# A macaron block on five engines: another issue order for the first, the last and the steady items, another order of the loads, and epsilon added by a reduce

## The diff under test

Epsilon is written once into a third column of the mean and variance, and the variance plus epsilon is a sum over that pair. Each stage now names the items that it is issued for (of=...), so that items 0 and 1 and item 15 stand at other places in the lists than items 2 to 14; the lists of items 2 to 14 change too. The first loads go in another order, the embeddings in one transfer for each chunk, the copies of the keys move from ScalarE to VectorE, and the weights of query and key are folded later. The second half of item 15 has a bank of its own for the transposed weights and one for the output, and the last store is split in two. The diff, cut to its core (the orders of GpSimd and ScalarE before are in the kernel above):

```diff
-        stats = sb("stats", [P, N + B, NJ, 6]); mv = sb("mv", [P, N + B, NJ, 2])
-        vare = sb("vare", [P, N + B, 3])
+        stats = sb("stats", [P, N + B, NJ, 6]); mv = sb("mv", [P, N + B, NJ, 3])
+        vare = sb("vare", [P, N + B, NJ])
...
-        FIRST, LAST = -4, N + 4
+        FIRST, LAST, STEP = -1, 18, 1
...
-        FIRST_NORMS = [0], [1, 2, 3], [4, 5, 6, 7]
...
+        FIRST_NORMS = [0], [1], [2, 3], [4, 5, 6, 7]
...
+        def y_bank(n, j):
+            return fill_bank(UP, FC // 2 - 1, N - 1) if (n, j) == (N - 1, NJ - 1) else bank[Y]
+        def turn_bank(n, j):
+            return bank[AUX] if (n, j) == (N - 1, NJ - 1) else bank[ST]
...
-            for b in range(1, 4):
-                load_x(b)
+            load_x(1)
+            load("wg", wg[:, :], wg_d)
+            load("wu", wu[:, :], wu_d)
+            load("down", down[1:P, 0], down_d[0:P - 1])
+            for c in range(1, FC):
+                load("down", down[:, c], down_d[c * P - 1:(c + 1) * P - 1])
+            load("down", down[0:1, 0], down_d[NE - 1:NE])
             load("qk", qw[:, :], qw_d)
             load("qk", kw[:, :], kw_d)
+            load("others", wd[:, :, :], wd_d.rearrange("(c p) d -> p c d", p=P))
+            load("others", up[1:P, 0], up_d[0:P - 1])
+            for c in range(1, FC):
+                load("others", up[:, c], up_d[c * P - 1:(c + 1) * P - 1])
+            load("others", up[0:1, 0], up_d[NE - 1:NE])
+            load_x(2)
+            load_x(3)
+            load("others", vw[:, :], vw_d)
...
+            for j in range(NJ):
+                sp.wait_ge(s_res[j], N)
+                sp.dma_start(out_d[B - 1, j * P:(j + 1) * P], x3[:, B - 1, j]).then_inc(s_out, 16)
...
+                do(i, 2, pair_sums, 0, 1, of=range(2, 16))
+                do(i, 2, candidates, of=range(2, 16))
+                do(i, 3, add_two, 1, of=range(2, 15))
+                do(i, 2, shift_best, of=range(2, 16))
+                do(i, 3, add_third, 1, of=range(2, 15))
+                do(i, 2, pair_sums, 1, 0, of=range(2, 15))
...
+                do(i, 3, pair_sums, 0, 0, of=[0])
+                do(i, 3, pair_sums, 0, 1, of=[0])
+                do(i, 3, candidates, of=[0])
...
+                do(i, 2, pair_sums, 1, 1, of=range(1, 16))
+                do(i, 2, pair_sums, 1, 0, of=[15])
+                do(i, 2, add_two, 0, of=[15])
+                do(i, 2, add_third, 0, of=[15])
+                do(i, 2, add_two, 1, of=[15])
+                do(i, 2, add_third, 1, of=[15])
+                att(i, 4, att_inverse_deviation)
+                do(i, 2, add_two, 0, of=range(2, 15))
+                do(i, 2, add_third, 0, of=range(2, 15))
+                do(i, 1, pair_sums, 0, 0, of=range(2, 16))
...
+            act_.dma_start(x0[:, 0], x_d[0].rearrange("(j p) d -> p j d", p=P)).then_inc(s_x[0], 16)
             act_.dma_start(keys[:, 0], keys_d[:, :, 0].rearrange("h k n -> k h n")).then_inc(s_ld["keys"], 16)
-            act_.dma_start(x0[:, 0], x_d[0].rearrange("(j p) d -> p j d", p=P)).then_inc(s_x[0], 16)
+            nc.scalar.preload_act_table_set("natural_log_exp_and_others")
...
+                do(i, 2, pair_exp, 1, 0, of=range(2, 15))
+                do(i, 1, copy_sims, 1, of=range(2, 16))
+                do(i, 2, pair_exp, 1, 2, of=[1])
+                do(i, 2, pair_exp, 1, 3, of=[1])
+                att(i, 4, att_copy_hT)
+                do(i, 2, pair_exp, 1, 1, of=range(2, 15))
+                do(i, 2, pair_exp, 1, 2, of=range(2, 15))
+                do(i, 1, silu_down, 0, of=range(2, 16))
+                do(i, 1, silu_gate, 0, of=range(2, 16))
+                do(i, 1, silu_gate, 2, of=range(2, 16))
+                att(i, 4, copy_tv)
+                do(i, 1, silu_down, 2, of=range(2, 16))
+                do(i, 1, top_exp, of=range(2, 15))
+                do(i, 2, pair_exp, 1, 3, of=range(2, 15))
+                do(i, 1, top_exp, of=[15])
+                do(i, 1, sum_ln, of=[15])
+                do(i, 1, pair_exp, 0, 0, of=[15])
+                do(i, 1, pair_exp, 0, 1, of=[15])
+                do(i, 1, pair_exp, 0, 2, of=[15])
+                do(i, 1, pair_exp, 0, 3, of=[15])
+                do(i, 1, pair_exp, 1, 0, of=[15])
+                do(i, 1, pair_exp, 1, 1, of=[15])
+                do(i, 1, pair_exp, 1, 2, of=[15])
+                do(i, 1, pair_exp, 1, 3, of=[15])
+                do(i, 1, sum_ln, of=range(2, 15))
+                att(i, 4, score_exp)
+                do(i, 1, pair_exp, 0, 0, of=range(2, 15))
+                do(i, 0, copy_hT, of=range(2, 16))
+                do(i, 1, pair_exp, 0, 1, of=range(2, 15))
+                do(i, 1, pair_exp, 0, 2, of=range(2, 15))
+                do(i, 0, normalise, of=[1])
+                do(i, 1, copy_sims, 0, of=[0])
+                do(i, 1, silu_gate, 0, of=[0])
+                once(i, 1, copy_qk_transposed)
+                do(i, 1, copy_sims, 1, of=[0])
+                do(i, 0, copy_hT, of=[1])
+                once(i, 1, negate_last)
+                do(i, 1, silu_gate, 2, of=[0])
+                once(i, 1, copy_down)
+                once(i, 1, scale_qk)
+                do(i, 0, silu_gate, 0, of=[1])
+                do(i, 0, copy_sims, 0, of=[1])
+                do(i, 1, silu_down, 0, of=[0])
+                do(i, 1, top_exp, of=[0])
+                do(i, 1, sum_ln, of=[0])
+                do(i, 0, copy_sims, 1, of=[1])
+                do(i, 1, pair_exp, 0, 0, of=[0])
+                do(i, 1, pair_exp, 0, 1, of=[0])
+                do(i, 1, pair_exp, 0, 2, of=[0])
+                do(i, 1, pair_exp, 0, 3, of=[0])
...
-                nc.vector.tensor_scalar_add(vare[:, n], variances(mv[:, n]), EPS).then_inc(s_ve, 1)
+                nc.vector.tensor_reduce(vare[:, n], mv[:, n, :, 1:3], AX.X, ALU.add).then_inc(s_ve, 1)
...
+            for e in range(2):
+                rows = slice(e * NQ, (e + 1) * NQ)
+                nc.vector.tensor_copy(keyB[rows, :, e], bank[2][rows, 0:H * NK].rearrange("p (m k) -> p m k", m=H)
+                                      ).then_inc(s_keyB, 1)
...
-                do(i, 2, residual, 1)
-                do(i, 1, mask, 1, 1)
-                att(i, 2, att_statistics)
-                do(i, 0, pair_best)
-                do(i, 0, gate_up, 0)
-                do(i, 1, weigh, 0)
-                late(i, -2, shift)
-                att(i, 3, score_max)
-                do(i, 1, mask, 1, 2)
-                do(i, 0, softmax_sum)
-                att(i, 2, att_mean_variance)
-                do(i, 1, mask, 1, 3)
-                do(i, 0, softmax_bias)
                 att(i, 2, att_add_eps)
+                att(i, 3, reciprocal)
+                do(i, 0, mask, 0, 0, of=range(2, 15))
+                do(i, 1, residual, 0, of=[1])
+                late(i, -3, mean_variance)
+                do(i, 0, mask, 0, 1, of=range(2, 15))
+                do(i, 1, residual, 0, of=range(2, 15))
+                do(i, 0, mask, 0, 2, of=range(2, 15))
+                att(i, 2, att_shift)
+                do(i, 0, gate_up, 2, of=range(2, 15))
+                do(i, 0, mask, 0, 3, of=range(2, 15))
+                do(i, 1, weigh, 1, of=range(1, 15))
+                do(i, 0, mask, 0, 0, of=[15])
+                do(i, 0, mask, 0, 1, of=[15])
+                do(i, 0, make_dense, 0, of=range(2, 15))
+                do(i, 0, mask, 1, 0, of=range(2, 15))
...
+                do(i, -1, side_best, 0, of=range(2, 16))
+                late(i, -3, add_eps)
+                do(i, -1, side_best, 1, of=range(2, 16))
+                do(i, 0, mask, 1, 2, of=[1])
+                do(i, 1, residual, 1, of=[1])
+                do(i, 0, mask, 1, 3, of=[1])
+                do(i, 0, weigh, 0, of=[1])
+                att(i, 3, add_attention)
+                do(i, 0, mask, 1, 1, of=range(2, 15))
                 late(i, -4, statistics)
-                do(i, 1, make_dense, 1)
-                do(i, 0, mask, 0, 0)
-                att(i, 2, att_shift)
-                do(i, 1, residual, 0)
-                do(i, 0, mask, 0, 1)
-                late(i, -4, mean_variance)
-                do(i, 0, mask, 0, 2)
-                do(i, 0, gate_up, 2)
-                att(i, 3, reciprocal)
-                late(i, -4, add_eps)
-                do(i, 0, mask, 0, 3)
-                do(i, 1, weigh, 1)
-                do(i, 0, make_dense, 0)
-                att(i, 3, add_attention)
-                do(i, 0, mask, 1, 0)
-                do(i, -1, side_best, 0)
-                do(i, -1, side_best, 1)
+                do(i, 0, mask, 1, 2, of=range(2, 15))
+                do(i, -1, pair_best, of=range(2, 16))
+                do(i, 1, residual, 1, of=range(2, 15))
+                do(i, 0, mask, 0, 2, of=[15])
+                do(i, -1, gate_up, 0, of=[15])
+                do(i, 0, gate_up, 2, of=[15])
+                do(i, 0, mask, 0, 3, of=[15])
+                do(i, 0, make_dense, 0, of=[15])
```

(232 more changed lines are left out.)

154 lines of the change are left out of this document (62 added, 92 removed).

## The program it belongs to

```python
x = x + 0.5 * ffn(layernorm(x), ...)
x = x + attention(layernorm(x), Qw, Kw, Vw)          # causal softmax
x = x + 0.5 * ffn(layernorm(x), ...)

def ffn(h):
    q = (h @ Wq).reshape(b, t, 2, H, 64)             # H = 4 heads
    sim = einsum('btphn,hkpn->pbthk', q, keys)       # 2 sides, 64 keys
    sx, sy = top_k(sim, 8)
    scores, pk = top_k(sx[..., :, None] + sy[..., None, :], 8)
    w = silu(h . down_embed[idx]) * softmax(scores)  # 8 of 512 experts
    experts = sum(w * up_embed[idx])
    return silu(h @ Wg + bg) * (h @ Wu + bu) @ Wd + bd + experts
```

## Baseline

| what | value |
|---|---|
| time, median of 3 runs | 282.01 us (280.62 to 282.33) |
| profiled execution, its own time | 280.54 us |
| its span | 278.6 us |
| TensorE busy | 247.9 us (89%) |
| VectorE busy | 245.1 us (88%) |
| GpSimd busy | 234.1 us (84%) |
| ScalarE busy | 233.1 us (84%) |

### Its profile

How to read it: one execution, slowest core, us unless ns; L and a number is a source line. 1 busy time by engine, 2 the same in 40 slices (tenths; PEclk the granted TensorE clock), 3 DMA queues, 4 the chain that set the end, 5 groups by cost and what they waited for, 6 DMA issues and landing times. The chain is left out here.

```text
span 278.6 us, 5489 instructions
## 1 busy us (share of the span) xinstructions
PE 247.9 (89%) x1425; PEld 199.0 (71%) x1425; DVE 245.1 (88%) x927; ACT 233.1 (84%) x450; POOL 234.1 (84%) x223
## 2 busy tenths in 40 slices
PE   3875797999999999999999999999898989898774
PEld 2563576778887888878788877887766666676663
DVE  2816889998999999999999999999998989888882
ACT  4759989899998989999899998987989798988730
POOL 3684989998979989899889988889899998989850
PEclk9979999999999999999999999999999999999979
DMA  6620000000000000000000000000000000000000
GB/s 188 165 72 0 4 0 0 1 4 0 1 4 0 2 0 1 4 0 0 4 1 0 4 1 0 11 12 1 21 0 20 2 20 0 24 0 19 0 21 19
DMA packets 7396, 4.35 MB, mean 16 GB/s; under 512 B 957, under 2 KB 6982, under 8 KB 7366
## 3 DMA queue, kind: packets, MB, share of 16 engines
q1 hardware_dynamic: 6804, 3.80, 5.0%
q10 hardware_dynamic: 562, 0.20, 0.3%
HBM read 2.95 MB, written 1.05 MB: 14 GB/s over the span
## 5 line engine op out<-in xcount | busy, mean ns | idle before, releaser
L239 POOL TENSOR_TENSOR pair<-sims 128x1024 f32<-128x1024 f32 x64 | 121.1, 1904 | 0.0
L418 ACT ACTIVATE bank<-pair,nbias 128x511 f32<-128x511 f32 x128 | 87.6, 688 | 18.4 <-DVE dense L599 13.8
L587 DVE SCALAR_TENSOR_TENSOR prob<-pair,top,bank 128x511 f32<-128x511 f32 x96 | 70.1, 737 | 2.9 <-ACT bank L418 2.7
L262 POOL TENSOR_TENSOR sums<-prob 128x512 f32<-128x512 f32 x32 | 40.8, 1275 | 12.7 <-DVE prob L587 12.7
L268 POOL TENSOR_TENSOR sums<-sums,prob 128x512 f32<-128x512 f32 x32 | 40.9, 1277 | 10.5 <-DVE prob L587 8.1
L741 PE MATMUL bank<-hT,downT 128*128 128x256 f32 x128 | 35.0, 397 | 13.7 <-ACT gate L393 12.9
L741 PEld LDWEIGHTS bank<-hT,downT 128*128 128x128 f32 x128 | 23.0, 194 | 21.8 <-issue 18.6
L767 PE MATMUL bank<-wd,act 128*128 128x128 f32 x256 | 37.1, 288 | 0.0
L741 PE MATMUL bank<-hT,wg 128*128 128x256 f32 x128 | 34.3, 391 | 2.6 <-DVE act L574 2.2
L775 PE MATMUL bank<-up,wT 128*128 128x128 f32 x256 | 34.8, 280 | 1.8 <-DVE wT L609 1.8
L775 PEld LDWEIGHTS bank<-up,wT 128*128 128x128 f32 x256 | 33.0, 196 | 2.7 <-DVE wT L609 2.0
(11 more groups left out here) (110 smaller groups left out, 422.6 us busy)
## 6 DMA issues: line engine op xcount, KB each, us to landing
out_x<-x SPq DMA_DIRECT2D x8, 128.0 KB, 1.8
x<-in_L_attn_x SPq DMA_DIRECT2D x7, 128.0 KB, 3.0
wq<-in_L_ffn_Wq SPq DMA_DIRECT2D x1, 256.0 KB, 2.8
wg<-in_L_ffn_Wg SPq DMA_DIRECT2D x1, 256.0 KB, 3.3
wu<-in_L_ffn_Wu SPq DMA_DIRECT2D x1, 256.0 KB, 3.8
wd<-in_L_ffn_Wd SPq DMA_DIRECT2D x1, 256.0 KB
down<-in_L_ffn_down_embed SPq DMA_DIRECT2D x1, 192.0 KB
up<-in_L_ffn_up_embed SPq DMA_DIRECT2D x1, 192.0 KB
```

Of the source, the lines that this page charges most:

```text
L239: nc.gpsimd.tensor_tensor(pair[:, q, j, hs].rearrange("p h (x y) -> p h x y", x=NX), simx.unsqueeze(3).to_broadcast([P, 2, NX, NK]), simy. ...
L262: nc.gpsimd.tensor_tensor(sums[:, q, j], prob[:, q, j, 0], prob[:, q, j, 1], ALU.add).then_inc(s_two[j], 1)
L418: nc.scalar.activation(bank[EXP + k % NEXPB][:, 0:NE - 1], pair[:, n % 2, j, h, 0:NE - 1], ACT.Exp, bias=nbias[:, n % 2, j * H + h:j * H + ...
L587: nc.vector.scalar_tensor_tensor(out=e if h == H - 1 else prob[:, q, j, h, 0:NE - 1], in0=pair[:, q, j, h, 0:NE - 1], scalar=top[:, q, j * ...
```

## A guess before measuring

VectorE was taken to bound the saturated middle, with slack before and after it. Start 3.5, end 2 and steady rounds 2 us sum to 7.5 us: 282.0 - 7.5 = 274.5 us, range 269 to 280.5.

## Timing with the edit

Run time went down by 2.7%.

The changed kernel takes 273.75 us (median of 4 runs, 273.42 to 273.82) beside 281.34 us for the kernel before (4 runs, 280.62 to 282.33). The ratio is 0.9726 with a 95% interval of 0.9687 to 0.9764, so it is 2.7% faster. The span of the profiled execution falls from 278.6 to 272.0 us.

The account below looks back on a forecast made before the run.

Parts of the forecast that it names:

- the part called worthless: The epsilon add in the norms, said to cost 0.17 us either way and to weigh nothing.
- The epsilon add costs 0.17 us either way and weighs nothing.: VectorE's add of epsilon to the variances in the norms: 0.17 us before and after, no part of the forecast gain.
- In the middle VectorE has no idle time, so no order of the same work can shorten it there.: Between 120 and 136 us: VectorE busy 16.00 of 16 us, so reordering the same work gains nothing.
- Steady rounds outside the middle: a win of 2 us.: Rounds outside the saturated middle: the new order may win or lose; a win of 2 us was taken.
- The start: a win of 3.5 us.: Kernel start: earlier embedding loads, exponential moved, items 0 and 1 interleaved; first mask near 21 us, 3.5 us won.
- The end: a win of 2 us, 0.6 of it by the own banks.: Last item: GpSimd's idle time and the wait for TensorE's MLP output shrink, by 2 us together.
- the term of the banks: Last item's end: own banks take about 0.6 us off the wait for TensorE's MLP output and GpSimd's idle time.
- the order of masks: Last item's end: the other order of masks wins perhaps 1.4 us.
- The way to a slower kernel: Steady rounds: a new 0.7 us wait in each of 14, 10 us, ending near 284.5 us; slower by over 1%: 0.12.

## Looking back

### Why the time was right and its reasons mostly were not

The forecast of 274.5 us lay 0.75 us from the measured 273.75 us, but the sum behind it (start 3.5, end 2, steady rounds 2 us) does not stand: the start lost time, and most of the gain came from the part called worthless. That its 7.5 us of gain come near the measured 281.34 - 273.75 = 7.59 us is luck.

**The main cause.** The change is faster because epsilon is no longer added by tensor_scalar, an operation of VectorE that waited for GpSimd. Two more kernels show it, one on each order of work: with the reduce in place of the add, and nothing else changed, the old order goes from 280.52 us (the kernel before, as measured beside the experiments) to 277.06 us (ratio 0.9843), and the new order from 285.68 to 273.75 us. The new order with the old add is 1.6% slower than the kernel before. So the reduce is what makes the whole a gain, and only with it does the new order help, by another 3.3 us (277.06 to 273.75). How much of these 3.3 us is order is not settled: the executions of the old order with the reduce went from 275.18 us at a mean granted TensorE clock of 0.994 to 278.01 us at 0.975, while those of the changed kernel took 273.42 to 273.82 us. Against the fastest of the former, 1.4 us are left.

**"The epsilon add costs 0.17 us either way and weighs nothing."** This step failed. An add took 0.16 to 0.17 us at the start, in the norms of the first half, while GpSimd was idle. In the middle rounds the same kind of instruction took 0.41 and 1.25 us by its medians: it started while GpSimd was inside a head addition of 1.28 us, and ended when that ended. When it started 0.01 us ahead of one it took 0.15 us. The Trainium skill (SBUF — State Buffer, section "Who interferes with whom") says that VectorE and GpSimd share a pair of ports under an exclusive lock, that whichever issues first holds it for its whole instruction, that tensor_scalar can take a mode that needs the pair, and that tensor_reduce never contends on this chip. The traces agree: of the 16 adds in the kernel before, 15 started inside a head addition of GpSimd and each ended within 0.03 us of it, while the reduce took 0.13 to 0.15 us in all 16 such norms of the old order, and as little in the changed kernel while GpSimd was inside its pair sums. A version that adds to two strided elements instead of three neighbouring ones waited as long (median 1248 ns) and the kernel took 280.48 us, so three neighbouring elements are not what makes it wait. That the ports are what the two engines contend for is the word of the Trainium skill, in the same section; the traces show the wait and which instruction ends it.

**"In the middle VectorE has no idle time, so no order of the same work can shorten it there."** This step failed with the first. VectorE's 16.00 of 16 us held about 1.4 us a round of waiting that the profile books as busy: 0.41 + 1.25 us for two adds that take 0.15 us each as a reduce (0.41 + 1.25 - 0.30 = 1.36 us). The stretch from item 3 to item 10, measured between the starts of their dense weights, fell from 118.35 to 111.76 us; this 6.59 us is about the whole 6.60 us by which the span fell. The reduce alone brings 3.63 us of it, with rounds of 16.42 in place of 16.84 us; the new lists on top of it bring 114.72 - 111.76 = 2.96 us, with rounds of 16.00 us. A round on the old lists so got back 0.42 of the 1.36 us. TensorE then had only 0.12 us of idle time in 16 us there, and none on the new lists; that TensorE keeps the rest is argued, not shown.

**Steady rounds outside the middle: a win of 2 us.** This step failed too. They lost 0.46 us (items 10 to 15: 74.03 us before, 74.49 after). VectorE had idle time there, but this order did not turn it into a shorter round; no run shows why.

**The start: a win of 3.5 us.** This step failed. The start lost 0.97 us by item 3, and the first masked product came at 25.42 us instead of 24.29. The forecast counted ScalarE's work from the first similarity copy on (about 9 us; it became 23.57 - 13.04 = 10.5 us up to the exponential) and took it as given that this copy comes at 10.90 us as before; it came at 13.04 us. Of these 2.14 us, 1.53 us arise before the first similarity product starts (9.40 us before, 10.93 after), and 0.61 us in the products: the copy follows their start by 1.50 us before and 2.11 us after. Loading the keys ahead of the first x moved the first masked product by 0.06 us only, so it is not the order of those two loads. The copies of the keys now stand on VectorE ahead of the first item's shift, which came at 7.39 instead of 6.47 us; that this and the work of item 1, which now runs between that of item 0, make up the loss is argued, not shown. TensorE's clock is not behind it: the changed kernel's profile has a mean of 0.60 of full speed from 30 to 35 us and 0.72 from 35 to 40 us, but an execution of it at a mean of 0.999 over the span took 273.81 us, as long as the profiled one at 0.987 (273.82 us).

**The end: a win of 2 us, 0.6 of it by the own banks.** The size was near (12.19 us from the last item's dense weights to the end before, 10.75 after), but the term of the banks failed: with the shared banks put back the changed kernel took 273.74 us (one execution) and this stretch 10.78 us. By the two traces the 1.44 us are 0.73 us between the two dense weights of the last item (5.81 and 5.08 us), 0.45 us from there to the last residual (3.84 and 3.39 us), where the MLP output now stands ahead of the last transposes instead of behind them, and 0.26 us behind the last residual (2.54 and 2.28 us), where the last store is half as large. The 0.73 us may be luck: in the trace of before, VectorE waited 0.71 us here for an output product of TensorE, at a mean granted clock of 0.79. Before (first two lines) and after:

```profile
262.00:270.00 8.00, 5.83 (x30) 4.87 (x31) 7.19 (x17) 4.52 (x7) 4.20 (x4) 0.79 0.04 10
...
268.48 0.29 DVE L615 SCALAR_TENSOR_TENSOR x<-bank,x 128x128 f32<-128x128 f32 x1 [0.71 <-PE bank L775]
...
264.00:272.00 8.00, 4.47 (x30) 3.62 (x30) 3.35 (x8) 0.34 (x1) 2.16 (x2) 1.00 0.06 16
```

That product took 2.07 us, and the same product of the second half 1.06 us. No trace has the old order's end at full clock, so how much of the 0.73 us is the order of masks and how much the clock stays open.

**The way to a slower kernel**, a new wait of 0.7 us in each of 14 rounds because the pair maxima come later, did not show: the middle rounds became shorter, 16.00 in place of 16.84 us. But its size was close to real for another reason: the new lists with the old add have rounds of 17.67 us, 0.83 us over the old ones, and that kernel took 285.68 us. There the adds waited for GpSimd's pair sums.

### What to carry to other kernels

A busy engine is not yet a limit: look for small instructions whose duration varies, and lay the long ones beside the timeline of the other engine; here three elements took 0.15 or 1.25 us by who started first. An operation's price is read where it runs, beside the neighbours that it has there, and not from a copy of it in another stage. When a change brings a new order and a new operation, test the two apart, each with and without the other: here the new operation turned the new order from a loss of 1.6% into a gain.

### What was not expected of the hardware

- A tensor_scalar of two or three fp32 elements in SBUF took 0.15 us, or as long as the running GpSimd instruction had left, up to 1.25 us on the old order and 1.56 us on the new, behind pair sums of 1.9 us. The wait appears as busy time of VectorE. The tensor_reduce over four elements took 0.13 to 0.15 us at the same places.
- Single-element tensor_scalar instructions with a scalar from memory, the shifts of the same norms in the kernel before, took 200 to 208 ns in all 32 cases, each of them while GpSimd was inside a pair sum. Why one element is free of the wait was not tried.
